# Splitting VectorE's routing assignment in three and re-ordering ScalarE and TensorE around it, in an attention and expert kernel

**Profile.** The page is one execution under the profiler, slowest core; times in us unless marked ns, Lnnn a source line. Parts: engine busy times, 40 slices in busy tenths (PEclk is TensorE's granted clock), DMA queues, the critical chain, the costliest instruction groups (busy, mean ns, idle before and its releaser), DMA issues.

```text
span 1572.3 us, 33128 instructions
## 1 busy us (share of the span) xinstructions
PE 1385.4 (88%) x8742; PEld 1054.7 (67%) x8742; DVE 1045.3 (66%) x4504; ACT 1062.6 (68%) x2886; POOL 609.5 (39%) x663
## 2 busy tenths in 40 slices
PE   3999999999999999999768888898989888889997
PEld 1555565565556556556556877887878787878886
DVE  3468998998898998998756444444444444436777
ACT  2789988988988988988652555565555555553332
POOL 1004444444444444444424354555555555550000
PEclk9899999999999999999878999999999999999999
DMA  7124344344344344342365544444444444418786
GB/s 228 64 98 157 126 153 161 118 161 153 120 166 149 121 162 149 127 179 106 113 200 171 184 136 142 143 145 136 144 139 146 140 142 136 122 33 300 275 284 211
DMA packets 142819, 241.27 MB, mean 153 GB/s; under 512 B 21035, under 2 KB 106925, under 8 KB 141360
## 3 DMA queue, kind: packets, MB, share of 16 engines
q1 hardware_dynamic: 116528, 171.74, 34.3%
q0 software_dynamic: 26112, 67.42, 12.0%
HBM read 101.68 MB, written 118.00 MB: 140 GB/s over the span
## 4 chain that ended last, share of the span: by engine, by line
PE 68%; DVE 12%; ACT 8%; issue 8%; another core or an unknown queue 3%; SPq 1%; ACTq 0%; DMA 0%; DVEq 0%
PE ps L878 16%; PE psS L888 8%; PE ps L618 7%; PE ps L810 6%; PE psS L676 4%; PE psS L685 4%; PE ps L869 3%; PE ps L627 3%; PE psS L819 2%; PE psO L698 2%; PE psS L672 2%; PE ps L714 2%; ACT arena L1012 2%; PE ps L630 2%
## 5 line engine op out<-in xcount | busy, mean ns | idle before, releaser
L568 POOL DMA_INDIRECT expert_out<-pay,dest x288 | 282.3, 980 | 273.9 <-DVE dest L1563 106.4
L547 POOL DMA_INDIRECT lists<-pay,slot x168 | 167.1, 994 | 240.2 <-DVE slot L1428 102.2
L1550 DVE TENSOR_TENSOR history<-history,ps 128x128 f32<-128x128 f32 x288 | 83.0, 288 | 232.5 <-ACT history L1182 152.5
L888 PE MATMUL psS<-arena,history 128*128 x576 | 183.0, 400 | 61.9 <-DVE history L1550 44.7
L1182 ACT ACTIVATE history<-ps 128x128 f32<-128x128 f32 x288 | 79.8, 277 | 227.1 <-PE ps L878 159.5
L1557 DVE TENSOR_SCALAR pay<-psS,dest 128x256 f32<-128x256 f32 x288 | 138.8, 482 | 76.8 <-PE psS L888 73.0
L878 PEld LDWEIGHTS ps<-pad,hist_j 128*128 128x128 f32 x1152 | 152.7, 195 | 13.5 <-ACT pad L1171 4.6
L878 PEld LDWEIGHTS ps<-pad 128*128 128x128 f32 x1152 | 150.6, 193 | 13.5 <-ACT pad L1171 4.0
L878 PE MATMUL ps<-pad,hist_j 128*128 128x128 f32 x1152 | 156.1, 280 | 2.5 <-ACT pad L1171 2.5
L878 PE MATMUL ps<-pad 128*128 128x128 f32 x1152 | 153.7, 277 | 2.3 <-ACT pad L1176 1.4
L888 PEld LDWEIGHTS psS<-arena,history 128*128 128x128 f32 x576 | 88.2, 193 | 79.8 <-issue 79.0
(11 more groups left out here) (195 smaller groups left out, 3174.6 us busy)
## 6 DMA issues: line engine op xcount, KB each, us to landing
lists<-pad SPq DMA_DIRECT2D x72, 516.0 KB, 7.2
pay<-lists SPq DMA_DIRECT2D x288, 129.0 KB
arena<-expert_out SPq DMA_DIRECT2D x32, 1024.0 KB, 5.6
pay<-pay SPq DMA_DIRECT2D x40, 384.0 KB, 3.4
x<-in_x SPq DMA_DIRECT2D x32, 256.0 KB
out<-arena SPq DMA_DIRECT2D x32, 256.0 KB, 4.6
arena<-arena SPq DMA_DIRECT2D x20, 384.0 KB, 3.2
arena<-in_ctx SPq DMA_DIRECT2D x32, 192.0 KB
```

The lines of the kernel that those rows point to most:

```text
L547: pool.indirect_dma_start(lists, bass.IndirectOffsetOnAxis(ap=slots(u)[:, j, k:k + 1], axis=0), paid(u)[:, j, k, :], None).then_inc(scat[u ...
L568: pool.indirect_dma_start(expert_out, bass.IndirectOffsetOnAxis(ap=dest[:, t % DESTS, 1:2], axis=0), yy[n], None, bounds_check=T * TOPK - ...
L888: pe.matmul(dbank[n % 2][:, 0:D], hh[:, n % 4, :], w_dn[:, at(e, 1), :].rearrange("p a n -> p (a n)"), start=True, stop=True)\
```

**Starting point.**

| what | value |
|---|---|
| median of 3 runs | 1569.1 us (1564.14 to 1574.06) |
| profiled execution, its time / span | 1574.09 us / 1572.3 us |
| busy over the span: PE, PEld, DVE, ACT, POOL | 88%, 67%, 66%, 68%, 39% |
| stretch of 390 to 520 us (130 us of the loop): PE, DVE, ACT, POOL busy | 121.29, 117.39, 117.37, 54.40 us |
| the same stretch: granted TensorE clock | 1.00 |
| stretch of 1000 to 1400 us (expert tiles): PE, DVE, ACT busy | 352.08, 170.19, 225.94 us |

**Task.**

```python
# layer 1: cross attention, per sequence, 4 heads of 64
xn, ln = layernorm(ctx), layernorm(layernorm(x))
q = ln @ Wq.T
k, v = split(concatenate([xn @ Wkv.T, ln @ Wlkv.T], axis=1))      # 256 keys
attn = softmax(mask(rmsnorm(q) * SCALE @ rmsnorm(k).T))
x = x + (attn @ v) @ Wo.T + bo
# layer 2: experts
tokens = layernorm(x)
scores = sigmoid(tokens @ router_weight.T); sfc = scores + router_bias
# best 2 of 4 groups, then the best 4 experts in them; weights normalised, times 2.5
x = x + sum_k weight_k * expert_k(tokens) + shared_expert(tokens)
```

**Change tried.** On VectorE, `assign` stops after its link 17, the inverse of the softmax sums of j = 0 follows, and the rest of the assignment (`assign_rest`), the statistics and `find_codes` come after that. The eight picks (`weigh_slot`) are issued one by one between the links of the norm chain, where the inverse for j = 1 stands as well; `give_slots` is issued after the heads are scaled. The squares' sums of j = 1 (`square_sums(a, 1)`) move behind the maxima of j = 1. On ScalarE the weighing of j = 0 stands ahead of the copies of the first query projection, and the copy of the transposed probabilities ahead of the key and value copies; some copies at the end of the step swap places. On TensorE the transposes of the probabilities of j = 0 stand ahead of the second query projection, the scores of j = 1 ahead of the value projection, both key transposes behind the second transposes of the probabilities, and the transposes of later inputs behind the second output projection. On GpSimd a unit's eight scatters are done as four in one step and four in the next, paced by other semaphores.

```diff
@@ -74,7 +74,7 @@
 
 RSQRT_STEPS = 8
 N_LINKS = 4 + RSQRT_STEPS
-G_LINKS, C_LINKS, A_LINKS, R_LINKS = 8, 13, 20, 23
+G_LINKS, C_LINKS, B_LINKS, A_LINKS, R_LINKS = 8, 13, 17, 20, 23
 BLANK_UNIT = 16 * 2 * TOPK // FILL
 CONSTS = 26
 MADE = 16
@@ -521,7 +521,12 @@
                                    place[:, :, :].rearrange("p j (k o) -> p j k o", o=1),
                                    float(u.n * 2 * P * TOPK), None, ALU.add).then_inc(placed, 1)
 
-            def scatter(u):
+            def scatter_row(u, j, k):
+                pool.indirect_dma_start(
+                    lists, bass.IndirectOffsetOnAxis(ap=slots(u)[:, j, k:k + 1], axis=0),
+                    paid(u)[:, j, k, :], None).then_inc(scat[u.n % 3], 16)
+
+            def scatter_first(u):
                 ge(pool, placed, u.n + 1)
                 if (u + 2).exists():
                     pool.wait_ge(spread[u.par], 32 * (u.i + 1))
@@ -529,38 +534,44 @@
                 if u.n == 0:
                     pool.wait_ge(blank_start, 16 * E // FILL)
                 ge(pool, blank[u.par], BLANK_UNIT * (u.i + 1))
+                paced = (u + 3).exists()
+                scatter_row(u, 0, 0)
+                scatter_row(u, 0, 1)
+                if paced:
+                    pool.wait_ge(pv_full, 2 * u.n + 8)
+                scatter_row(u, 0, 2)
+                if paced:
+                    pool.wait_ge(y_full, 2 * u.n + 8)
+                scatter_row(u, 0, 3)
+
+            def scatter_second(u):
                 paced = (u + 4).exists()
-                for j in range(2):
-                    for k in range(TOPK):
-                        if paced and (j, k) == (0, 2):
-                            pool.wait_ge(pb_full, 2 * u.n + 10)
-                        if paced and (j, k) == (0, 3):
-                            pool.wait_ge(s_full, 2 * u.n + 8)
-                        if paced and (j, k) == (1, 0):
-                            pool.wait_ge(pv_full, 2 * u.n + 7)
-                        if paced and (j, k) == (1, 1):
-                            pool.wait_ge(y_full, 2 * u.n + 7)
-                        if paced and (j, k) == (1, 2):
-                            pool.wait_ge(pt_full, 2 * u.n + 8)
-                        if paced and (j, k) == (1, 3):
-                            pool.wait_ge(pv_full, 2 * u.n + 8)
-                        pool.indirect_dma_start(
-                            lists, bass.IndirectOffsetOnAxis(ap=slots(u)[:, j, k:k + 1], axis=0),
-                            paid(u)[:, j, k, :], None).then_inc(scat[u.n % 3], 16)
+                scatter_row(u, 1, 0)
+                if paced:
+                    pool.wait_ge(pt_full, 2 * u.n + 9)
+                scatter_row(u, 1, 1)
+                if paced:
+                    pool.wait_ge(t_n, u.n + 3)
+                scatter_row(u, 1, 2)
+                if paced:
+                    pool.wait_ge(s_full, 2 * u.n + 10)
+                scatter_row(u, 1, 3)
 
             def step(s):
                 a, r = s + 1, s + -3
                 if a.exists():
                     add_bias(a)
                     mask_bias(a)
+                if (s + -4).exists():
+                    scatter_second(s + -4)
                 if r.exists():
                     places(r)
-                    scatter(r)
+                    scatter_first(r)
 
             mask_bias(Unit(0, 0))
             pool.wait_ge(consts, 16 * CONSTS)
             add_bias(Unit(0, 0))
-            in_order(step, UNITS + 3)
+            in_order(step, UNITS + 4)
 
             def scatter_tile(t, n):
                 pool.wait_ge(dest_kept, t + 1)
@@ -753,29 +764,30 @@
                 if a.exists():
                     project_q(a, 0)
                     project_kv(a)
+                turn_probs(s, 0)
+                if a.exists():
                     project_q(a, 1)
-                turn_probs(s, 0)
                 if cc.exists():
                     turn_n1(cc)
+                scores(s, 1)
                 if a.exists():
                     project_v(a, 0)
-                scores(s, 1)
                 mix_values(s, 0)
                 if a.exists():
                     project_v(a, 1)
                 if cc.exists():
                     logits(cc)
                 out_proj(s, 0)
+                turn_probs(s, 1)
                 if a.exists():
                     turn_k(a, 0)
-                turn_probs(s, 1)
+                    turn_k(a, 1)
+                mix_values(s, 1)
                 if a.exists():
-                    turn_k(a, 1)
                     turn_q(a)
-                mix_values(s, 1)
+                out_proj(s, 1)
                 if (s + 2).exists():
                     turn_inputs(s + 2)
-                out_proj(s, 1)
 
             turn_inputs(Unit(0, 0))
             project_q(Unit(0, 0), 0)
@@ -1059,14 +1071,13 @@
                 if (s + 2).exists():
                     normalise_x(s + 2)
                 exps(s, 0)
+                weigh_probs(s, 0)
                 if a.exists():
                     projected_q(a, 0)
-                weigh_probs(s, 0)
+                probs_copy(s, 0)
                 if a.exists():
                     projected_kv(a, 0)
                     projected_kv(a, 1)
-                probs_copy(s, 0)
-                if a.exists():
                     projected_q(a, 1)
                 if cc.exists():
                     n1_copy(cc)
@@ -1080,16 +1091,17 @@
                 if cc.exists():
                     logit_exp(cc)
                 if a.exists():
-                    k_copy(a, 0)
+                    values_copy(a, 1)
                 probs_copy(s, 1)
                 if a.exists():
+                    k_copy(a, 0)
                     k_copy(a, 1)
-                    q_copy(a)
-                    values_copy(a, 1)
                 else:
                     rows_to_scatter(s + -1, 0)
                     rows_to_scatter(s + -1, 1)
                 o_copy(s, 1)
+                if a.exists():
+                    q_copy(a)
                 if (s + 2).exists():
                     inputs(s + 2)
 
@@ -1220,13 +1232,15 @@
         def _(dve):
             dve.wait_ge(made, MADE)
 
-            def chain(order, per_unit, u):
+            def chain(order, per_unit, u, meanwhile=None):
 
                 n = [0]
 
                 def link(ins):
                     n[0] += 1
                     ins.then_inc(order, 1)
+                    if meanwhile:
+                        meanwhile(n[0])
                     ge(dve, order, per_unit * u.n + n[0])
 
                 return link, n
@@ -1266,9 +1280,9 @@
                 dve.tensor_reduce(va[:, 6 + 12 * j:18 + 12 * j],
                                   sq[:, j, :].rearrange("p (g d) -> p g d", d=DH), AX, ALU.add).then_inc(ss_done, 1)
 
-            def norms(run):
-
-                link, n = chain(dN, N_LINKS, run)
+            def norms(run, meanwhile=None):
+
+                link, n = chain(dN, N_LINKS, run, meanwhile)
                 n[0] = 2
                 new, old = parts_of(run)
                 heads = run + -2
@@ -1403,6 +1417,13 @@
                 dve.tensor_tensor(wts[:, :, :], wts[:, :, :],
                                   wsum[:, :].rearrange("p (j o) -> p j o", o=1).to_broadcast(both), ALU.mult)
                 link(dve.tensor_tensor(off_n[:, :, :], given[:, u.par:u.par + 1, :], need[:, :, :], ALU.subtract))
+                assert n[0] == B_LINKS, n[0]
+
+            def assign_rest(u):
+
+                link, n = chain(dR, R_LINKS, u)
+                n[0] = B_LINKS
+                both = [P, 2, E]
                 link(dve.tensor_tensor(delta[:, :, :], off_n[:, :, :], off[:, :, :], ALU.subtract))
                 dve.tensor_tensor(later[:, :, :], later[:, :, :], delta[:, :, :].to_broadcast(both), ALU.mult)
                 link(dve.scalar_tensor_tensor(moved[:, :, :], new[:, :, :], 0.0, delta[:, :, :], ALU.is_gt, ALU.mult))
@@ -1412,7 +1433,7 @@
                 link(dve.tensor_copy(history[:, at(u.n, 1), :], given[:, u.par:u.par + 1, :]))
                 assert n[0] == A_LINKS, n[0]
 
-            def find_slots(u):
+            def find_codes(u):
 
                 link, n = chain(dR, R_LINKS, u)
                 n[0] = A_LINKS
@@ -1420,17 +1441,38 @@
                 for j in range(2):
                     m = dve.max(c8[:, j, :], code2[:, j, :])
                 link(m)
-                for j in range(2):
-                    for k in range(TOPK):
-                        m = dve.scalar_tensor_tensor(wj[:, j, k, :], code2[:, j, :], c8[:, j, k:k + 1], wts[:, j, :],
-                                                     ALU.is_equal, ALU.mult, accum_out=paid(u)[:, j, k, D:D + 1])
-                link(m)
+                assert n[0] == R_LINKS - 1, n[0]
+
+            def weigh_slot(u, q):
+
+                j, k = q // TOPK, q % TOPK
+                m = dve.scalar_tensor_tensor(wj[:, j, k, :], code2[:, j, :], c8[:, j, k:k + 1], wts[:, j, :],
```

(41 more changed lines are left out.)

**Predicted.** The prediction took a ring through three engines, none full, to bound the loop: +1.2 us in VectorE's gapless part, -0.5 us on the way back, so +0.7 us over about 28 steps, some +20 us: 1588 us, range 1560 to 1606.

**After the run.** Slower: a run takes 6.0% more time than it did.

| | median | runs | beside the kernel before |
|---|---|---|---|
| before | 1571.55 us | 10 (1563.92 to 1575.17) | |
| changed | 1665.28 us | 10 (1658.94 to 1673.41) | ratio 1.0605 (95% interval 1.0579 to 1.0632) |

The change costs 94 us, some five times what was forecast, and the time lies outside the range. The profiled execution has a span of 1659.3 us.

A forecast was written before the change was run, and what follows sets the result against it.

The forecast's parts named there:

- the later scatters have room before their buffer is needed again: GpSimd's scatters in the loop: moved later, they were claimed to fit before their buffer is needed; no time was added.
- The ring through VectorE: Loop cycle through three engines, none full: VectorE's gapless work, then exponentials, weighing, transposes and scores; forecast +0.7 us a step.
- VectorE's gapless part: VectorE from maxima of j = 1 to next maxima of j = 0, 12.71 us; square sums and picks add 1.2 us.
- the way back: Exponentials, weighing, transposes and scores to the maxima of j = 1, where VectorE idles 0.53 and 0.37 us; net -0.5 us.
- The direction: Whole kernel: slower, chance 0.53, against 0.21 faster and 0.26 within 1%.
- the expert stage stays as it is: Expert stage: claimed unchanged, so the forecast time comes from the loop's steps with routing.
- the weighing gains by standing ahead of the query copies: Weighing of j = 0 begins some 1.1 us earlier, also since the inverse no longer waits for the whole assignment.
- The query projection behind the transposes: TensorE's second query projection, now ahead of the second scores, outweighs the value projection that leaves there: +0.6 us.

**Why the prediction was wrong.**

**The main cause: GpSimd's scatters.** The change gives the routing slots late in the step, behind the norms, and the four scatters that wait for them run some 1.3 us apart over TensorE's second output projection, the transposes of the next inputs and the next scores. ScalarE, which waits for these transposes with nothing else to do, starts mostly 1.4 to 2.9 us after their modelled end, in place of 0.04. With the eight scatters moved into the following step, and nothing else undone, the kernel takes 1573.55 us, a ratio of 1.0062 to the kernel before (1563.51 us beside it), in place of 1665.28 us and 1.0605: some 90% of the loss is gone, and the step falls from 26.56 to 23.74 us. With only one of them left over the transposes and its predecessor 2.7 us ahead, the ratio is 1.0072.

**The prediction looked at the scatters' buffers and not at what runs beside them.** It disposed of GpSimd in a sentence, that the later scatters have room before their buffer is needed again, and so put their new place at nothing in its sum; that is the step that failed, and it cost 2.82 of the 3.18 us a step. The room is there (ScalarE's writing into that buffer shows no wait in the trace), but it was the wrong question. In the kernel before, scatters were tied to events of TensorE, so that the last two ahead of the transposes' end started 2.6 and 0.30 us before it; in the change only two of these four scatters have such a wait, and both are met when GpSimd reaches them: the scatters follow 0.30 us after one another's end, with or without a wait. In the trace of after the first three of the four start 2.9, 1.5 and 0.27 us ahead of the transposes' end; in 23 steps with this pattern the copies start 1.44 to 2.9 us after that end, in all 23, and in the one step where the second scatter came only 0.09 us after that end, with the first 2.9 us ahead, they start 0.04 us after it.

**What a late signal costs.** The idle time ahead of the inputs' copies is 76.8 us with the change and 23.4 us with the scatters moved; 53.4 us over the 27 steps with scatters are 2.0 us a step. The rest is read as following from it: the copies lead to the exponentials and their weighing, TensorE waits 2.07 us for the weighing, and in 15 of 23 steps its granted clock falls from 1.00 to 0.50 (2.4 to 1.2 GHz), so that the query projection takes 3.65 us where it took 1.98. The rows of that line show it over 130 to 730 us, the changed kernel first, then the one with the scatters moved (count, busy us, mean ns, idle time before):

```profile
L629 PE MATMUL ps<-arena 128*128 128x512 f32 x180 | 109.4, 739 | 23.6 <-ACT arena L970 21.8 <-issue 1.8
```
```profile
L626 PE MATMUL ps<-arena 128*128 128x512 f32 x200 | 97.9, 612 | 0.0
```

Eight of them a step at 739 in place of 612 ns are 1.0 us. Together with the 2.0 us that makes 3.0, and measured is 26.56 - 23.74 = 2.82 us a step. With the scatters moved, TensorE still waits 1.19 us for the weighing, and the clock stays at 1.00: its fall goes with the late signals. Filling that gap alone, by moving the query projection back ahead of the transposes, left 1652.11 us (ratio 1.0557, interval 1.0493 to 1.0621); the idle time ahead of the copies stayed, at 80.7 us, and the clock fell elsewhere.

**The ring through VectorE was mis-sized, and it does not close the step.** The prediction took it that work moved into VectorE's gapless part, from the maxima of j = 1 to the next maxima of j = 0, lengthens the step: +1.2 us there, -0.5 us on the way back, +0.7 us in all. With the scatters out of the way the step is longer by 23.74 - 23.38 = 0.36 us, half of that. VectorE's part grew from 12.71 to 13.35 us (409.40 to 422.75 in that trace), by 0.64 and not 1.2 us; the way back shrank from 10.68 to 10.36 us (399.04 to 409.40), by 0.32 and not 0.5 us. And by the chain of waits only the start of VectorE's gapless part, the norms, is what the step waits for, even in the kernel before: there the chain leaves VectorE behind the scaling of the heads and runs through TensorE to the transposes of the probabilities.

```profile
412.24 0.95 DVE arena L1300
413.20 0.04 issue
413.24 0.33 PE ps L653
...
425.70 1.91 PE ps L618 x4
427.61 0.87 PE psS L685 x8
```

With the scatters moved it leaves VectorE at the same place, and VectorE waits 0.35 us for the last exponential before it inverts the sums. The chain then runs through the inputs' transposes, which the change puts last in the step, and through ScalarE, which goes on from their copies to the exponentials without a gap:

```profile
418.61 1.03 PE ps L722 x4
419.63 0.45 PE ps L594 x4
420.09 0.02 issue
420.11 0.35 ACT arena L967
```

The second output projection and then the transposes stand on the path here; in the kernel before they were the other way about, and ScalarE waited 0.16 us. That the new place of the transposes is what leaves the 0.36 us is read from this chain and was not tried by itself; VectorE's path is nearly as long, as its maxima end at 423.96 and the exponentials start at 424.02.

**What was right.** The direction, which holds with the scatters moved as well (1.0036 to 1.0088), though most of the measured loss came of another cause; that the expert stage stays as it is; and that the weighing gains by standing ahead of the query copies: it begins 2.25 us after the first exponential in place of 3.28, so 1.03 us earlier, where some 1.1 us were forecast. The query projection behind the transposes was taken for a loss of 0.6 us. It was a gain: put back ahead of the transposes, with the scatters moved in both kernels, it made the step 24.16 us in place of 23.74.

**What stays open.** Why TensorE's signals come late. The rows give modelled ends for TensorE, but the trace also holds the times at which semaphores were counted up, and these speak for signals held back more than for late matmuls. At the end of the step shown, the signal of the context's transposes comes at 433.49, 2.56 us after their modelled end, and that of the next scores 0.11 us later, though ten matmuls with some 1.7 us of rows stand between them. On time, a signal comes 0.01 to 0.03 us after the modelled end.

Nor does the lateness begin with the change. In the kernel before, four scatters start from 405.02 on, some 1.3 us apart, and the fifth waits for the first value product. That product ends at 409.17, and the scatter starts 2.0 us later, where the next one starts 0.28 us after the projection that it waits for:

```profile
408.08 1.09 PE L698 MATMUL psO<-arena 128*64 128x128 f32 x16
```
```profile
411.18 0.96 POOL L547 DMA_INDIRECT lists<-pay,slot  x1 [1.29 <-remote]
```

By its semaphore this signal is late by 1.74 us (median of 25 steps) in the kernel before, and still by 1.06 us with the scatters moved, but nothing that sets the step waits for it there. So the late signals cost time where they fall on the inputs' transposes, for which ScalarE waits. Which signals are held is not explained by succession alone: in the kernel before, the second scores end while the same scatters run, and the maxima that wait for them start 0.05 us after the scores' modelled end in all but one of the waits. Whether it is the issuing of the scatters or their transfers that hold a signal was not tried. The rival that scatters in succession anywhere near the end of a step do it was tried in the kernel before, with four scatters behind the second value product; that cost 1.0335, but by the rows through another collision, GpSimd's addition of the bias with VectorE's assignment (0.365 to 1.866 us for one operation), with no transposes seen late.

**What to carry to other kernels.**

When a change moves the moment at which a helper engine's work becomes ready, follow that work to its new place and list what waits on a signal there; room in its buffers says nothing about that. A late signal costs time only where something waits for it. Waits that pace an engine hold only as long as they are not already met: check after a reorder whether each still separates anything. And where a wait in a trace is put down to nothing, look at what the other engines started within a microsecond of the signal, and move that one thing alone.

**What the runs showed of the hardware.**

- With indirect scatters of GpSimd 1.27 us apart, ScalarE's copies that wait for TensorE's transposes started 1.45, 2.2 or 2.9 us after their modelled end in 23 of 23 steps, where they otherwise start 0.04 us after it; with 2.7 us between two scatters they were on time. In the kernel before, the signal of a value product behind four such scatters came 1.74 us late (median), while scores that ended among the scatters were seen on time.
- An operation of VectorE on 128 x 32 integers took 1.87 in place of 0.37 us when GpSimd's 128 x 512 addition started 0.52 us after it, and ended with the addition.
- A VectorE pick with its accumulator costs the norm chain little: link and pick follow at 0.27 us, where the links alone took 0.22 to 0.23 us and eight picks alone 1.50 us.
